# Sparse graph attention: the sum over a tile's weighted values, on TensorE or on VectorE

## What was changed

For the tiles 0 to 9 and the odd tiles from 11 on, VectorE stops after it has weighted the values in the ring. TensorE then forms the turned sum: for each half of the 256 columns it multiplies each slot's block of 128 x 128 by the identity and adds the products up in PSUM, in place of one transpose of the finished sum. A gather that reuses a unit of such a tile waits until TensorE has turned it. The other tiles stay as they were.

```diff
+    PE_SUMS = [n for n in range(T) if n < 10 or n % 2]
...
             def gather(n):
                 s, u, c = sorted_at[n], ring_at[n], cap[n]
                 pool.wait_ge(rec_made, group_of[n] + 1)
-                wait(pool, ctx_ready, max(ring_after[n], n - GB) + 1)
+                room = max(ring_after[n], n - GB)
+                wait(pool, ctx_ready, room + 1)
+                wait(pool, attT_ps, max((m + 1 for m in PE_SUMS if m <= room), default=0))
                 wait(pool, x_kept, max(ring_after[n], n - GB) + 1)
...
-                link(nc.vector.tensor_tensor(by_head, by_head, w.unsqueeze(3).to_broadcast([P, c + 1, H, DK]), ALU.mult))
+                weighted = nc.vector.tensor_tensor(by_head, by_head, w.unsqueeze(3).to_broadcast([P, c + 1, H, DK]), ALU.mult)
+                if n in PE_SUMS:
+                    weighted.then_inc(ctx_ready, 1)
+                    return
+                link(weighted)
                 left = c + 1
                 while left > 2:
                     half = left // 2
...
             def turn_ctx(n):
                 pe.wait_ge(ctx_ready, n + 1)
                 wait(pe, h_ready, n - 1)
+                u, c = ring_at[n], cap[n]
                 for k in range(KD):
-                    ins = nc.tensor.transpose(bank[6 + n % 2][:, k * P:(k + 1) * P], ctx_sb[n % 2][:, k * P:(k + 1) * P],
-                                              ident[:, :])
+                    turned_ctx = bank[6 + n % 2][:, k * P:(k + 1) * P]
+                    if n in PE_SUMS:
+                        for i in range(c + 1):
+                            ins = nc.tensor.matmul(turned_ctx, ring[:, u + 1 + i, D + k * P:D + (k + 1) * P], ident[:, :],
+                                                   start=i == 0, stop=i == c)
+                    else:
+                        ins = nc.tensor.transpose(turned_ctx, ctx_sb[n % 2][:, k * P:(k + 1) * P], ident[:, :])
                 ins.then_inc(attT_ps, 1)
```

## The program it belongs to

```python
mask = adj.astype(jnp.float32) + jnp.eye(n, dtype=jnp.float32)
q, k, v = ((h @ W.T + b).reshape(n, N_HEADS, D_K) for W, b in ((Wq, bq), (Wk, bk), (Wv, bv)))
scores = jnp.einsum('nhd,mhd->hnm', q, k) / jnp.sqrt(jnp.float32(D_K))
scores = jnp.where(mask[None, :, :] == 0, jnp.float32(-1000000000.0), scores)
attn = jax.nn.softmax(scores, axis=-1)
ctx = jnp.einsum('hnm,mhd->nhd', attn, v).reshape(n, D_MODEL)
h1 = _layer_norm(h + ctx @ Wo.T + bo, ln1_g, ln1_b)
ff = jax.nn.relu(h1 @ W1.T + b1) @ W2.T + b2
return _layer_norm(h1 + ff, ln2_g, ln2_b)
```

## Where the time went without the edit

| what | value |
|---|---|
| time, median of 3 | 681.51 us (680.24 to 684.38) |
| the profiled execution | 682.82 us, span 681.0 us |
| TensorE, matmuls | busy 514.9 us, 76% |
| TensorE, weight loads | busy 392.7 us, 58% |
| VectorE | busy 480.3 us, 71% |
| ScalarE | busy 319.8 us, 47% |
| GpSimd | busy 333.0 us, 49% |
| mean granted clock of TensorE | 0.885 of full speed |
| chain that ended last, by engine | VectorE 44%, TensorE 38%, issue 7%, GpSimd 4% |

### Its profile

One profiled execution on the slowest core, in us unless ns is written; L12 is line 12 of the kernel. 1 busy time (PEld: TensorE's weight loads), 2 busy tenths in 40 slices (PEclk: granted clock), 3 DMA queues, 4 the chain that ended last, 5 costly groups with the idle time before them and its releaser, 6 DMA issues.

```text
span 681.0 us, 8271 instructions
## 1 busy us (share of the span) xinstructions
PE 514.9 (76%) x2353; PEld 392.7 (58%) x2353; DVE 480.3 (71%) x1149; ACT 319.8 (47%) x673; POOL 333.0 (49%) x342
## 2 busy tenths in 40 slices
PE   2899999353455467878598797998999577999990
PEld 1565565242333355657486576776877455777880
DVE  7454666745878898898977999799855799960121
ACT  1534244236364254656474343564554534555641
POOL 6100000047650446885377087888888888621113
PEclk9899999787777687878798798998999788999995
DMA  8999999999999566778375034546553344300001
GB/s 232 355 406 404 372 404 401 371 318 418 409 418 378 226 224 266 265 235 288 143 270 163 9 117 115 155 128 180 153 166 97 108 144 125 94 23 16 17 16 48
DMA packets 55968, 147.76 MB, mean 217 GB/s; under 512 B 14781, under 2 KB 29885, under 8 KB 47729
## 3 DMA queue, kind: packets, MB, share of 16 engines
q1 hardware_dynamic: 36016, 92.05, 36.1%
q0 software_dynamic: 19904, 55.16, 25.3%
HBM read 141.32 MB, written 20.97 MB: 238 GB/s over the span
## 4 chain that ended last, share of the span: by engine, by line
DVE 44%; PE 38%; issue 7%; POOL 4%; DMA 2%; ACT 2%; POOLq 1%; DVEq 0%; ACTq 0%
PE bank L1231 9%; PE bank L1134 7%; PE bank L1218 6%; PE bank L1116 6%; DVE ring L958 6%; DVE score L939 5%; DVE ring L938 5%; DVE ring L962 4%; POOL ring L535 3%; PE bank L1118 3%; DMA ring<-rec_scratch,rec 2%; DVE words_left L788 2%; DVE ring L763 2%; PE bank L1198 2%; DVE words L792 2%
## 5 line engine op out<-in xcount | busy, mean ns | idle before, releaser
L535 POOL DMA_INDIRECT ring<-rec_scratch,rec x172 | 221.3, 1287 | 52.4 <-issue 52.4
L590 ACT ACTIVATE adj_b_sb<-adj_i_sb 128x2048 bf16<-128x2048 int32 x64 | 121.8, 1905 | 112.6 <-DMA adj_i_sb<-in_adj 98.3
L1218 PE MATMUL bank<-h1T,w_sb 128*128 128x256 f32 x512 | 123.8, 394 | 9.6 <-ACT uT L664 9.6
L1231 PE MATMUL bank<-w_sb,uT 128*128 128x256 f32 x512 | 126.0, 402 | 3.2 <-ACT uT L664 3.1
L531 POOL DMA_INDIRECT ring<-rec_scratch,rec x32 | 42.2, 1320 | 156.8 <-issue 145.2
L1218 PEld LDWEIGHTS bank<-h1T,w_sb 128*128 128x128 f32 x512 | 99.4, 199 | 27.3 <-issue 13.8
L1231 PEld LDWEIGHTS bank<-w_sb,uT 128*128 128x128 f32 x512 | 101.4, 203 | 20.1 <-ACT uT L664 5.5
L1134 PE MATMUL bank<-adj_b_sb,bit_diag 128*128 128x256 bf16 x512 | 80.3, 322 | 14.1 <-DVE adj_b_sb L779 14.1
L664 ACT ACTIVATE uT<-bank,b_sb 128x256 f32<-128x256 f32 x128 | 58.0, 474 | 69.1 <-PE bank L1218 69.1
L1134 PEld LDWEIGHTS bank<-adj_b_sb,bit_diag 128*128 128x128 bf16 x512 | 59.1, 116 | 31.5 <-issue 13.4
L1116 PE MATMUL bank<-early,ring 128*128 128x512 f32 x128 | 63.0, 616 | 18.0 <-DMA early<-in_bv 12.4
(11 more groups left out here) (135 smaller groups left out, 703.5 us busy)
## 6 DMA issues: line engine op xcount, KB each, us to landing
adj_i_sb<-in_adj SPq DMA_DIRECT2D x64, 1024.0 KB, 8.6
rec_scratch<-y_sb SPq DMA_DIRECT2D x12, 384.0 KB, 9.2
ring<-in_xT SPq DMA_DIRECT2D x32, 128.0 KB, 7.8
rec_scratch<-uT SPq DMA_DIRECT2D x10, 384.0 KB, 9.7
rec_scratch<-ring SPq DMA_DIRECT2D x10, 384.0 KB, 9.7
ring<-rec_scratch,rec POOLq DMA_INDIRECT x204, 4.7
rec_scratch<-in_x SPq DMA_DIRECT2D x8, 384.0 KB, 9.0
rec_scratch<-in_x SPq DMA_DIRECT2D x2, 512.0 KB, 10.9
```

Of the source, the lines that this page charges most:

```text
L535: pool.indirect_dma_start(ring[:, u + 2 + i, :], None, kv_rows, bass.IndirectOffsetOnAxis(rec[:, s, i:i + 1], 0), bounds_check=2 * N - 1, ...
L590: nc.scalar.activation(adj_b_sb[:, i % BB, :], adj_i_sb[:, i % AB, :], ACT.Square, accum_out=row_sum[:, t, half:half + 1]).then_inc(adj_ca ...
L1218: ins = nc.tensor.matmul(ff1_ps_at(u, f), w1_sb[:, k, f * P:(f + 1) * P], h1T[:, k, :], start=k == 0, stop=k == KD - 1)
L1231: nc.tensor.matmul(ff2_bank(u, i)[:, 0:D], uT[:, f, i * P:(i + 1) * P], w2_sb[:, f, :], start=f == 0, stop=False)
```

## Forecast, written ahead of the run

TensorE and VectorE were taken to share the limit, alternating on the path. With +2 us early, +7 where TensorE leads, -10 where VectorE leads and the gathers unchanged, it predicted 680 us, between 664 and 696.

## Measured

New time over old: 1.0079, so slower.

The changed kernel takes 686.48 us (median of 16, 682.25 to 690.96), against 680.70 us for the kernel before beside it. The ratio is 1.0079, with a 95% interval of 1.006 to 1.0097: slower by 0.8%. The profiled execution took 687.91 us, its span is 685.8 us.

A forecast was written before the change was run, and what follows sets the result against it.

The forecast's parts named there:

- The amounts moved: Over the 21 moved tiles: VectorE loses about 40 us of additions, TensorE gains about 56 us, at 0.11 us a pass.
- The early steps: While the adjacency is packed: each step stays within 0.4 us, the sixteen-slot tile loses about 2 us; +2 us in all.
- the term for the stretches where VectorE leads: Late stretches where VectorE leads: -10 us, with 5 us coming back around the second large odd tile.
- term for TensorE's lead: Late, where TensorE has almost no idle time: odd tiles of four to eight values cost 1.6 to 3.3 us each; +7 us.
- The way to slower that was named: Gathers wait for TensorE's turn, holding GpSimd and the reciprocal roots; 30 us of late TensorE work exposed by half: 696 us.

## Looking back

### Why the prediction was wrong

The main cause: the additions that the change takes from VectorE are worth less to the kernel's time than the products that it gives to TensorE cost. The additions, 39 us of VectorE's work, are worth 19.6 us (with TensorE adding nothing in their place the kernel took 661.89 us, 681.46 before), and the products cost 34.5 us when they are put behind VectorE's additions (716.00 us). The two do not simply add up: with both done 5.8 us are left, 686.48 against 680.70 us. The clearest single place is the end, where the last two moved tiles, 29 and 31, cost 3.6 us: with just these back on VectorE the kernel took 682.89 us.

- **The amounts moved** were right for VectorE: 40 us expected, 39.3 us fewer busy in the profile. For TensorE the count of passes (matmul instructions) was right, 552. The price of one, 0.11 us, was read from a late step and holds at the full clock: 7.86/68 = 0.116 us for tile 27. In the first four moved tiles, at half the clock, a pass took 0.23 to 0.24 us.
- **The early steps**, expected at about 2 us slower, came out at 2.5 us: with tiles 0 to 9 alone on TensorE the kernel took 683.57 us against 681.05, ratio 1.0039 (1.0016 to 1.0062). A single step of five values took 9.96 us from weighting to the end of packing, 10.09 before, within the 0.4 us that were forecast, but by luck: the products took 4.64 us in place of the 2.2 forecast, and the two packings behind them came down from 6.00 to 3.66 us, as the clock had risen by then. The 2 us were put on the large tile 9. From its weighting to that of tile 11 the changed kernel took 2.0 us longer than the kernel before; with tile 9 back on VectorE (beside tiles 29 and 31) it was 0.6 us. But that brought no gain that can be told in the time of the whole kernel: ratio 1.0022 against 1.0017. Which early tiles bring the loss is not settled.
- **The failed step** is the term for the stretches where VectorE leads: 10 us were to come back there, 5 of them around the large tile 27. With the 7 us of the term for TensorE's lead the odd tiles from 11 on were to bring 3 us net; moved alone they cost 2.1 us (683.16 against 681.05 us). So some 5 us of the credit are missing, if the 7 us are right. The trace shows why around tile 27. VectorE loses 5.1 us of additions there, and then waits 4.24 us for the gathered rows of tile 29, where it had no wait before: its next weighting follows only 0.9 us sooner. With TensorE adding nothing it waits 4.04 us at the same place and gains 1.1 us, so the credit was not there to be had even for free. The forecast took the gathers as unchanged and did not ask when the next rows arrive. TensorE's 68 passes, 7.86 us, run beside that wait and put TensorE in the lead, and the kernel comes to the next second product with a lag of 1.6 us, where it had 1.7 at the weighting. Moving tiles 11 to 27 in addition to the first ten takes the ratio from 1.0039 to 1.0017, a gain of some 1.5 us, and the two intervals overlap. Where else VectorE led and what came back there was not measured tile by tile.
- **The term for TensorE's lead**, 7 us, was of the right kind. The part of it that was measured alone is the last two odd tiles. There VectorE has no more work that the end waits for, so the saving is worth nothing: the products' chain pieces of 3.57 and 1.79 us replace two turns of 0.38 to 0.44 us each, and the time measured 3.6 us. These tiles should have been a line of their own in the sum, with no credit against them.
- **The way to slower that was named**, gathers held by TensorE's turn, was not the main one: with that wait alone, behind short turns, the kernel took 682.06 us, ratio 1.0006 (0.9988 to 1.0024), and with the long turns but tiles 29 and 31 back on VectorE the ratio was 1.0017. In the changed kernel GpSimd does wait 31.3 us for the products at four gathers; its share in the loss was not measured alone.

### What to carry to other kernels

When work moves between two engines that alternate on the path, price what the giver loses and what the taker gains apart, stretch by stretch, and credit a saving only up to the point where the other engine's chain takes the lead or the next data are not there yet. The cheapest test is to leave the moved work out altogether: here it showed that 39 us of VectorE were worth 20 us at best, so a taker that adds more than 20 us to the path loses. Do not move work to the engine that runs the tail alone: of about 4.5 us that the products added to its last steps here, 3.6 were paid.

### What the runs showed of the hardware

The granted clock moved the cost from one group to another. In an early step TensorE came from a pause of 6.5 us (8.2 before), and whatever stood first ran at 0.50, the level of 1.2 GHz: the packing before (3.41 us for 16 passes), the products after (4.64 us for 20), while the packing behind them then took 1.91 and 1.75 us at 0.94 and 1.00. The Trainium skill, TensorE: Matmul & The Clock Gate, Part 1: The HAM clock gate, describes just this: the throttled state is the default, and activity releases it. The trace agrees with 0.50 at the start of this step and 1.00 at its end. The mean clock rose from 0.885 to 0.915, and the time rose with it. With the products left out it was 0.903, and the time fell to 661.89 us: by itself the mean clock says nothing about the time.

A float32 product is two matmul instructions, and one over 256 columns takes 3.46/16 = 0.216 us at a clock of 1.00, about two clocks of 2.4 GHz for each column, so about four for the product. The Trainium skill, FP8 and Floating Point Precision, TensorE Precision Notes, has a true float32 product take four passes through the array; with one clock for a column in each of them, the trace agrees with it. A transpose is one instruction, so the turn of a finished sum is two of them, 0.38 to 0.44 us in the chain, and the products are four for each value, 7.86/17 = 0.46 us.
